# A Mamba-2 and expert layer: exponents masked by a second matmul, in a second-half stage regrouped by heads

### What does this kernel compute?

```python
xn = layernorm(x)
# branch 1: state-space mixer, 64 heads of 64 columns, state 128
z, xBC, dt = split(xn @ in_proj_w.T)
x, B, C = split(silu(causal_conv(xBC, taps=4)))
dt = softplus(dt + dt_bias); Adt = -exp(A_log) * dt
L = exp(segsum(Adt))                      # 0 above the diagonal
y = (C @ B.T * L) @ (x * dt) + exp(cumsum(Adt)) * (C @ state) + x * D
y = rmsnorm(y) * silu(z) * norm_w
out1 = y @ out_proj_w.T
# branch 2: 8 experts of width 1024, the best two for each token
h = silu(xn @ Wup[e] + bup[e])
out2 = sum(score[e] * (h @ Wdown[e] + bdown[e]) for e in top2)
return x + out1 + out2
```

### What does the change do?

It regroups the second half of the kernel. The up-projection of the experts goes to stage 2, between the half tiles of the convolution. Stages 3 and 4 become one: it takes 8 groups of 8 heads, and in each of them the 16 chunks, so 128 steps of 512 columns. A step computes its own decay matrices (27 contraction rows instead of 99) and uses them from SBUF, and the z of the step is computed a step ahead for 6 of the 8 groups. The causal mask enters the exponent by a second matmul, an identity times a matrix of 0 and -1e30, in the same PSUM accumulation; VectorE's clamp is gone, and ScalarE takes the exp from PSUM. D enters as a second matmul for each head with a diagonal matrix. The decay of the state goes from GpSimd to VectorE. Down-weights are gathered in four pieces instead of two, and the down-projection has one PSUM bank instead of three. The norm weights are applied where the gated rows are evicted, by four activations for each step, and no longer to the output weights in the last stage. The diff is cut to the loops and the parts that carry this.

```diff
     def phase2(self):
...
+        def ups(n):
+            if not U0 <= n < U1:
+                return range(0)
+            w = U1 - U0
+            return range(2 * NBLK * (n - U0) // w, 2 * NBLK * (n - U0 + 1) // w)
+
+        def mid(n):
+            if n == U0 - 1:
+                return [("t", 0)]
+            return [("h", u // 2) for u in ups(n - 1) if u % 2 == 1]
+
+        def post(n):
+            seq = [("t", 1)] if n == U0 - 1 else []
+            for u in ups(n):
+                if u + 2 < 2 * NBLK:
+                    seq.append(("t", u + 2))
+                seq.append(("u", u))
+            return seq + [("s", name) for name, at in small_at.items() if at == n]
+
...
+        def conv_set(n):
+            return n % 3 if n < N2 else n % 2
+
...
+            def up(u):
+                b, h = divmod(u, 2)
+                e.wait_ge(self.s_wl[h], 16 * (b + 1))
+                e.wait_ge(s_tev, 2 * b + 2)
+                if u == 0:
+                    e.wait_ge(s_cd, cd(N2 - 1, "cv0"))
+                if b >= 1:
+                    e.wait_ge(s_uh, u - 1)
+                bank = pb[5 + h]
+                e.matmul(bank[:, :], self.eqT[:, b:b + 1].broadcast_to([16, 128]),
+                         self.bup[:, h * 512:(h + 1) * 512], start=True, stop=False)
+                for k in range(KT):
+                    m = e.matmul(bank[:, :], xT[b % 2][:, k * 128:(k + 1) * 128],
+                                 wbuf[h][:, k * 512:(k + 1) * 512],
+                                 start=False, stop=(k == KT - 1))
+                m.then_inc(s_um, 1)
...
             for n in range(NHALF):
                 j, hf = divmod(n, 2)
                 if hf == 0:
                     e.wait_ge(self.s_wx[j % 3], 16 * (j // 3 + 1))
+                if set_user_before(n) is not None:
+                    e.wait_ge(s_cd, cd(set_user_before(n), "cv0"))
                 for b2 in range(2):
                     t0 = hf * HT + b2 * 512
                     for k in range(KT):
+                        m = e.matmul(pb[conv_bank(n, b2)][:, :],
                                      wx[j % 3][:, k * 128:(k + 1) * 128],
                                      self.xnT[:, k, t0:t0 + 512],
                                      start=(k == 0), stop=(k == KT - 1))
+                    if b2 == 0:
+                        for job in mid(n):
+                            run(job)
                 m.then_inc(s_xm, 1)
                 if n >= 2 and transposed(n - 2):
                     transposes(n - 2)
...
     def phase3(self):
...
+        def downs(k):
+            if k < D0 or k >= D1:
+                return range(0)
+            if k < NZ0:
+                w = NZ0 - D0
+                return range(DQ * (k - D0) // w, DQ * (k - D0 + 1) // w)
+            w = D1 - NZ0
+            return range(DQ + (NDU - DQ) * (k - NZ0) // w,
+                         DQ + (NDU - DQ) * (k - NZ0 + 1) // w)
+
...
+        def pool(e):
+            row = e.alloc_register("last_expert_row3")
+            e.reg_mov(row, EXP * 128 - 1)
+            for i in range(4):
+                e.dma_start(dl[i][24:27, :], self.one3_h).then_inc(s_one, 16)
+            for i in range(3):
+                e.dma_start(dr[i][0:24, :], self.negHE_h).then_inc(s_neg, 16)
+            for fs in (2, 3):
+                e.dma_start(wz[fs % 2][:, :], self.wz_h[fs]).then_inc(self.s_wz[fs % 2], 16)
+            for k in range(NI):
+                for n in downs(k):
+                    b, u = divmod(n - 1, 4)
+                    if n >= 1 and b + 1 < NBLK:
+                        e.wait_ge(s_dn, n)
+                        e.indirect_dma_start(
+                            self.wd_piece(u), None, self.wdn_h[u],
+                            bass.IndirectOffsetOnAxis(self.wi[:, b + 1:b + 2], 0),
+                            bounds_check=row, oob_is_err=False).then_inc(self.s_wd[u], 16)
+                if k % NCH == 0 and 3 <= k // NCH <= 6:
+                    fs = k // NCH + 1
+                    e.wait_ge(s_zm, NCH * (fs - 3))
+                    e.dma_start(wz[fs % 2][:, :], self.wz_h[fs]).then_inc(self.s_wz[fs % 2], 16)
+                if k == D1:
+                    e.wait_ge(s_dn, NDU)
+                    for h in range(2):
+                        e.dma_start(self.wbuf[h][:, :], self.wo_h[0, :, h * 8192:(h + 1) * 8192]
+                                    ).then_inc(self.s_wo[0], 16)
+
...
-            def decay(d):
-                c, r8 = divmod(d, 8)
-                n, dd = divmod(d, 2)
-                if r8 == 0:
-                    if c >= 1:
-                        e.wait_ge(s_gm, c)
-                    e.matmul(pb[5][:, 0:128], self.bct[:, c * CH:(c + 1) * CH],
-                             self.bct[:, T + c * CH:T + (c + 1) * CH],
-                             start=True, stop=True).then_inc(s_g, 1)
-                e.wait_ge(s_dl[(d // 4) % 4], 16 * (d // 16 + 1))
-                e.wait_ge(s_dr[n % 2], 16 * (n // 2 + 1))
-                if d >= 1:
-                    e.wait_ge(s_cl, d)
-                for b2 in range(2):
-                    c0 = dd * 1024 + b2 * 512
-                    m = e.matmul(pb[3 + b2][:, :], dl[(d // 4) % 4][:, :],
-                                 dr[n % 2][:, c0:c0 + 512], start=True, stop=True)
-                m.then_inc(s_dm, 1)
-
...
+            def decay(k):
+                e.wait_ge(s_dl[k % 4], 16 * (k // 4 + 1))
+                e.wait_ge(s_dr[k % 3], 16 * (k // 3 + 1))
+                if k >= 1:
+                    e.wait_ge(s_ex, k)
+                for b2 in range(2):
+                    e.matmul(pb[1 + b2][:, :], dl[k % 4][:, :],
+                             dr[k % 3][:, b2 * 512:(b2 + 1) * 512], start=True, stop=False)
+                    m = e.matmul(pb[1 + b2][:, :].rearrange("p (h l) -> p h l", h=4),
+                                 self.id16[:, :],
+                                 neg[:, :].unsqueeze(1).broadcast_to([128, 4, CH]),
+                                 start=False, stop=True)
+                m.then_inc(s_dm, 1)
+
...
+            def zgroup(k):
+                fs, c = divmod(k, NCH)
+                n = k - NZ0
+                e.wait_ge(self.s_wz[fs % 2], 16 * (fs // 2 + 1))
+                if n >= 1:
+                    e.wait_ge(s_zs, n)
+                for j in range(KT):
+                    m = e.matmul(pb[0][:, :], self.xnT[:, j, c * CH:(c + 1) * CH],
+                                 wz[fs % 2][:, j * 512:(j + 1) * 512],
+                                 start=(j == 0), stop=(j == KT - 1))
+                m.then_inc(s_zm, 1)
...
+            def yoff(k):
+                c = k % NCH
+                i = n_off(k)
+                e.wait_ge(s_p16, i + 1)
                 if i >= 1:
+                    e.wait_ge(s_e1, i)
+                e.matmul(pb[3][:, :], self.bct[:, T + c * CH:T + (c + 1) * CH],
+                         P16[i % 2][:, :], start=True, stop=True).then_inc(s_yo, 1)
+
...
+            def state(k):
+                c = k % NCH
+                i = n_state(k)
+                e.wait_ge(s_xd, i + 1)
+                if i >= 1:
+                    e.wait_ge(s_pa, i)
+                e.matmul(pb[4][:, :], btok[:, c * 128:(c + 1) * 128], Xd[i % 2][:, :],
+                         start=True, stop=True).then_inc(s_st, 1)
+
+            def ydiag(k):
+                e.wait_ge(s_m, k + 1)
+                e.wait_ge(s_x[k % 4], 16 * (k // 4 + 1))
+                e.wait_ge(s_di, k // NCH + 1)
+                if k >= 1:
+                    e.wait_ge(s_y, k)
+                for h in range(8):
+                    out = pb[5][:, h * PP:(h + 1) * PP]
+                    xh = xc[k % 4][:, h * PP:(h + 1) * PP]
+                    e.matmul(out, di[:, h * CH:(h + 1) * CH], xh, start=True, stop=False)
+                    m = e.matmul(out, Mt[k % 3][:, h * CH:(h + 1) * CH], xh,
+                                 start=False, stop=True)
+                m.then_inc(s_yd, 1)
+
...
+            def down(n):
+                b, u = divmod(n, 4)
+                e.wait_ge(self.s_wd[u], 16 * (b + 1))
+                if u == 0:
+                    e.wait_ge(s_hd[b % 2], 16 * (b // 2 + 1))
+                if n >= 1:
+                    e.wait_ge(s_de, n)
+                w = self.wd_piece(u)
+                for j in range(8):
+                    m = e.matmul(pb[6][:, :], hd[b % 2][:, j * 128:(j + 1) * 128],
+                                 w[:, j * 512:(j + 1) * 512], start=(j == 0), stop=(j == 7))
+                m.then_inc(s_dn, 1)
+
...
+            for k in range(NI):
+                c = k % NCH
+                d1, d2 = first_downs(k)
+                if k + 1 < NI:
+                    decay(k + 1)
+                if k + 1 < NCH:
+                    gram(k + 1)
+                if c >= 1:
+                    yoff(k)
+                if c < NCH - 1:
+                    state(k)
+                for n in d1:
+                    down(n)
```

(164 more changed lines are left out.)

1310 lines of the change are left out of this document (531 added, 779 removed), and 4 rows, old and new, of the table r.

### Where does the old version spend its time?

The page is one execution under the profiler, slowest core; times in us unless marked ns, Lnnn a source line. Parts: engine busy times, 40 slices in busy tenths (PEclk is TensorE's granted clock), DMA queues, the critical chain, the costliest instruction groups (busy, mean ns, idle before and its releaser), DMA issues. The chain is left out here.

```text
span 3132.2 us, 39614 instructions; the slowest of 8 cores (3103.8 to 3132.2 us)
## 1 busy us (share of the span) xinstructions
PE 2446.3 (78%) x13613; PEld 1163.2 (37%) x13613; DVE 1401.2 (45%) x1660; ACT 977.1 (31%) x1191; POOL 593.2 (19%) x448
## 2 busy tenths in 40 slices
PE   4778999795969997988899665666566463699999
PEld 2444444342434443433344232333233231244444
DVE  4443666442534433433334355545565362533332
ACT  3443444332434433433334243333343230000000
POOL 0000031000011111111111054544555340000000
PEclk9879999897989998999999888878888786899999
DMA  9431266347324556455753578888878859264441
GB/s 194 111 115 47 54 70 90 67 83 127 64 68 122 150 147 152 123 143 141 164 122 118 126 210 191 215 204 193 193 192 197 190 166 221 68 222 135 155 162 41
DMA packets 216321, 434.54 MB, mean 139 GB/s; under 512 B 112346, under 2 KB 129576, under 8 KB 202176
## 3 DMA queue, kind: packets, MB, share of 16 engines
q1 hardware_dynamic: 172848, 273.99, 29.2%
q0 software_dynamic: 43280, 158.01, 27.9%
HBM read 929.97 MB, written 142.68 MB: 342 GB/s over the span
## 5 line engine op out<-in xcount | busy, mean ns | idle before, releaser
L1514 PE MATMUL psumAll<-wbuf,hd 128*128 128x512 bf16 x1248 | 348.9, 430 | 297.0 <-DMA wbuf<-wtab,wi 250.6
L624 PE MATMUL psumAll<-xnTb,wx 128*128 128x512 bf16 x2176 | 489.4, 384 | 2.3 <-PEq L387 2.3
L1831 PE MATMUL psumAll<-wo,ygc 128*128 128x512 bf16 x2048 | 454.5, 383 | 42.0 <-DVE wo L1754 28.2
L1215 PE MATMUL psumAll<-wz,xnTb 128*128 128x512 bf16 x1536 | 362.9, 387 | 7.9 <-DVE z L1318 7.9
L1831 PEld LDWEIGHTS psumAll<-wo,ygc 128*128 128x128 bf16 x2048 | 200.2, 98 | 295.7 <-issue 69.5
L624 PEld LDWEIGHTS psumAll<-xnTb,wx 128*128 128x128 bf16 x2176 | 213.0, 99 | 253.1 <-issue 16.6
L1514 PEld LDWEIGHTS psumAll<-wbuf,hd 128*128 128x128 bf16 x1248 | 126.0, 107 | 464.3 <-issue 368.6
L1175 PE MATMUL psumAll<-wbuf,xT 128*128 128x512 bf16 x1248 | 293.3, 390 | 0.0
L764 DVE SCALAR_TENSOR_TENSOR cacc<-psumAll,convw_s,cacc 128x1023 f32<-128x1023 f32 (+2 forms) x204 | 260.8, 1278 | 11.0 <-issue 0.4
L1215 PEld LDWEIGHTS psumAll<-wz,xnTb 128*128 128x128 bf16 x1536 | 152.0, 99 | 198.6 <-issue 22.8
L1245 ACT ACTIVATE Mt<-e 128x1024 bf16<-128x1024 f32 x128 | 135.0, 1057 | 268.7 <-DVE e L1303 151.7
(11 more groups left out here) (219 smaller groups left out, 2793.4 us busy)
## 6 DMA issues: line engine op xcount, KB each, us to landing
mg<-Mt SPq DMA_DIRECT2D x64, 512.0 KB, 4.7
Mb<-mg SPq DMA_DIRECT2D x64, 512.0 KB
ys<-yst SPq DMA_DIRECT2D x39, 512.0 KB
wx<-wx POOLq DMA_DIRECT2D x34, 512.0 KB
xt<-x SPq DMA_DIRECT2D x16, 1024.0 KB, 7.7
wz<-wz POOLq DMA_DIRECT2D x8, 2048.0 KB, 27.6
xg<-xgst SPq DMA_DIRECT2D x64, 256.0 KB
xc<-xg SPq DMA_DIRECT2D x64, 256.0 KB
```

Of the source, the lines that this page charges most:

```text
L624: m = e.matmul(pb[(n % 3) * 2 + b2][:, :], wx[j % 3][:, k * 128:(k + 1) * 128], self.xnT[:, k, t0:t0 + 512], start=(k == 0), stop=(k == KT ...
L1215: m = e.matmul(job_bank(("z", n))[:, :], self.xnT[:, k, tt * 128:(tt + 1) * 128], wz[fs % 2][:, k * 512:(k + 1) * 512], start=(k == 0), st ...
L1514: m = e.matmul(pb[5 + n % 3][:, :], hd[b % 2][:, j * 128:(j + 1) * 128], wbuf[u // 2][:, c:c + 512], start=(j == 0), stop=(j == 7))
L1831: m = e.matmul(pb[n % 4][:, :], ygc[t % 3][:, j * 128:(j + 1) * 128], wo[s][:, j * 512:(j + 1) * 512], start=(j == 0), stop=(j == 31))
```

### What were the times without the change?

| | |
|---|---|
| time, median of 3 runs | 3338.42 us (3136.33 to 3357.56) |
| the profiled execution | 3133.75 us, span 3132.2 us on the slowest core |
| span of the other cores | 3103.8 to 3132.1 us |
| PE busy | 2446.3 us (78%), 13613 matmuls |
| DVE busy | 1401.2 us (45%) |
| ACT busy | 977.1 us (31%) |
| POOL busy | 593.2 us (19%) |
| mean granted TensorE clock | 0.893 of full speed (2.4 GHz) on this core |
| DMA | 434.54 MB, mean 139 GB/s |
| first and last matmul start, stage 2 (L624) | 296.6 to 874.3 us |
| stage 3 (z, L1215) | 907.0 to 1768.6 us |
| stage 4 (down, L1514) | 1819.9 to 2568.3 us |
| stage 5 (output, L1831) | 2616.9 to 3126.5 us |

### Faster or slower?

The kernel after took 3006.79 us in the median of 4 runs (2985.94 to 3097.53), beside 3237.64 us (3136.33 to 3357.56) for the kernel before. The profiled execution took 3017.19 us against 3133.75.

A forecast was written before the change was run, and what follows sets the result against it. PE was to bind throughout once stages 3 and 4 became one stream. From 3134 us, stage 2 adds 386, the fused stage saves 640 and the output stage 15: 2865, plus 55 for latencies and clock, 2920 us; range 2820 to 3070.

The forecast's parts named there:

- the three steps: Changes forecast against 3134 us: stage 2 plus 386, fused stage minus 640, output stage minus 15, giving 2865 us.
- the 55 us added for latencies: Whole kernel: 55 us added to the sum of 2865 for semaphore latencies and a lower clock in the denser stream.
- 990 instead of 604: Stage 2 with the up-projection: some 920 us of PE, and with waits in the denser routing part 990 us, not 604.
- the allowance: Stage 2: waits in the denser routing part, which take it from some 920 us of PE to 990 us.
- 1070 were forecast: Fused stage: 936 us of steps, perhaps 70 of down-weight waits, 60 of start and drain; about 1070 instead of 1710.
- 48 steps without z at 5.5 us and 80 with z at 8.4 us: Fused stage: steps without z held by VectorE, those with z by PE at a clock of 0.93, together 936 us.
- held by VectorE: Fused stage, steps without z: VectorE sets their length, about 5.5 us each.
- 70 us of waits for down-weights: Fused stage: waits for down-weights where the expert changes, costing perhaps 70 us.
- start and drain: Fused stage: its start and drain, 60 us of the forecast total of about 1070.
- The sum of matmuls: Fused stage, full-clock rates: z 333, down 271, exponents with mask 111, state and output 52, heads 61, transposes 28; 856 us.
- a GpSimd queue that issues gathers between its vector work: Old stage 4: down-projections wait 250.6 us for gathered weights that one GpSimd queue issues between its vector work.
- the mask matmul: Fused stage: second matmul of the exponents, counted within the 111 us of PE for exponents with the mask matmul.

### Why the direction was right and the size was not

**The main cause.** The change is faster (ratio 0.956, 0.944 to 0.968) because PE no longer stands still for the down-weights. The kernel before idled 250.6 us for them in a stage of 810 us; in the changed kernel, where the down-projections lie between the matmuls of z and of the state, no wait of PE names them on any core. Two runs price the transfers. With the weights moved only once, the kernel before fell from 3125.5 to 2989.2 us, 136 us; the same edit to the changed kernel took 45 us from its fused stage. So about 90 us of transfers are hidden. With nothing moved the kernel before still had 78 to 137 us of waits, by core, for these gathers; in the changed kernel no wait names them. The filled stage also ran at a higher granted clock, 0.98 in its long part where the old stage 4 had 0.80: the same 1248 down-projection matmuls kept PE busy for 304.4 us instead of 348.9. Against this stands what the change newly loses in stage 2, below, and 55 us more of busy PE in all.

**The forecast and its sum.** The forecast was 2920 us, with a range of 2820 to 3070, against 3134 before; the runs behind the ratio took 2986 to 3017 us (mean 3000, and 3137 before). That is inside the range, but of a gain of 214 us only 137 came. In the profiled executions, as means of the 8 cores, the convolution of stage 2 went from 579 to 1055 us from its first to its last matmul, 476 more where 386 were forecast. From there to the first matmul of the output projection it took 1114 us instead of 1725, 612 less where 640 were forecast. The output projection fell from 513 to 499 us, 14 where 15 were forecast. So the three steps together missed by 119 us, 90 of them in stage 2, and the 55 us added for latencies covered about half. The metric is the slowest core, and it is now 45 us above the mean of the cores where it was 12 before; that is 33 us more of the shortfall.

**Wrong: the size of stage 2's waits.** The failed step was the term "990 instead of 604" for the stage that takes in the up-projection: 920 us of PE and 70 of waits. It took 1081 us (1055 from the first to the last matmul of the convolution and the 26 that followed in the kernel before), 91 too many. PE's work was not more than forecast: on the slowest core it was busy for 899 of 1085 us, so it stood still for 186. Two causes are priced.

- One buffer for the transposed hidden rows. Its store of 256 KB lands in 3.2 us, but in 25 to 33 us where 4 to 5 MB of gathered weights move meanwhile; ScalarE waits for it in order, and PE waits for ScalarE, 43 to 66 us by core. With a second buffer stage 2 took 41 us less and the kernel had a ratio of 0.938. In the part from the first up-projection on it took 829 us, against 859 to 867 in five kernels with one buffer, so some 33 us are the buffer's, and the rest is within what executions differ by.
- 32 scatters of single words, now issued within 40 us. With 28 of them left out stage 2 took 43 us less. The part before the first up-projection took 153 us, against 181 to 188 in four kernels with all of them, so 28 to 35 us are theirs. Issuing four for each half tile, instead of sixteen for two, gained nothing (196 us in that part, ratio 0.954).

The waits for up-weights, 48 to 60 us by core, were inside the allowance. The two causes are some 65 of the 91 us; the rest is not traced, and a kernel with both edits was not run.

**The fused stage: near by luck.** This is the stage that holds z, the decay matrices, the state and the down-projections. It was forecast that PE would bind it, and in the 96 steps with z this came true: PE is busy for 678 of 705 us in a stretch of them. The total, 1100 us with start and end where 1070 were forecast, came from errors that cancel. The forecast counted 48 steps without z at 5.5 us and 80 with z at 8.4 us, 936 us; the kernel has 32 and 96, which at these prices are 982 us. On the slowest core, by the starts of the exps, a step took 6.9 us without z and 8.5 us with it, 1036 us in all. The steps without z were to be held by VectorE; in a stretch of them PE was busy for 145 of 179 us and VectorE for 113, so VectorE's own work did not set them. On the other side stood 70 us of waits for down-weights, and no wait names these; what is left for start and drain is 64 us, where 60 were forecast. The sum of matmuls, 856 us at the full-clock rate, was about 6% low: with the weight transfers taken away PE was busy for 907 of 950 us on one core at a clock of 0.99.

**Half right: why PE waited.** That PE waits for gathered down-weights in the kernel before was right. I had put it to a GpSimd queue that issues gathers between its vector work. With that vector work left out 225.1 us of waits stayed, on a core that had 228.2 with it, and the kernel took 3095.9 us; without the loads of the decay matrices 215.8 us stayed, of 250.6, and it took 3087.0, both against 3125.5. The bytes at a change of expert are what costs most. The rest is left by elimination to the way from the last reader over the gather's issue to its landing; no run shows it alone.

**Too dear by half: the mask matmul.** It was priced at its full length, 55 us for 256 matmuls. Without it the fused stage fell by 28 us. For these 28 us the second matmul frees VectorE of a clamp that took 156 us of its time, and for which PE waited 23.2 us before. The fused stage with the clamp was not run, so which of the two is cheaper there is not shown.

### What carries over to other kernels?

When two stages are merged to fill idle time, list the small transfers on which an in-order engine waits (a single store buffer, the eviction behind it) and ask which large transfer will now be in the queues beside them: the big wait goes, and waits of up to 27 us appear behind stores that else land in 3. A second buffer of 256 KB brought some 33 us here, leaving out 256 matmuls 28. Prices for waits should be taken from the stage with its new traffic, not from the old one. And the steps of each kind should be counted from the loop: a total that comes out right can hide two wrong terms.

### What did the runs show of the hardware that was not expected?

While scatters of 128 single words each are under way, TensorE slows, with nothing that the profile shows it to wait for. The timeline of PE in the changed kernel on core 7 while 32 of them are issued:

```profile
361.01 0.59 PE L783 MATMUL psumAll<-xnTb,wx 128*128 128x512 bf16 x1 [3.04 <-issue]
364.48 0.58 PE L783 MATMUL psumAll<-xnTb,wx 128*128 128x512 bf16 x1 [2.88 <-issue]
367.93 0.59 PE L783 MATMUL psumAll<-xnTb,wx 128*128 128x512 bf16 x1 [2.86 <-issue]
371.37 0.59 PE L783 MATMUL psumAll<-xnTb,wx 128*128 128x512 bf16 x1 [2.86 <-issue]
```

One matmul every 3.4 us, where one follows another after 0.217 us; the weight loads between them start at 362.72, 366.22 and 369.66 us, so PE starts an instruction every 1.7 us. It lasts 44 us on this core. The idle time named issue was 33 to 36 us on the four cores of one die and 0 to 16 us on the other (12 to 29 and 0 to 6 in three other kernels with the same scatters), and 0 on all eight with 28 scatters fewer. The DMA view of the stretch from 360 to 380 us has one queue:

```profile
q0 software_dynamic: 131, 0.11, 77.0%
```

This is the queue of the scatters and of GpSimd's other transfers. It moved 0.11 MB in 131 packets, and they took 77% of the time of the 16 DMA engines. The Trainium skill ("Runtime: NRT & Kernel Launch", section on instruction fetch mechanics) says that each engine's sequencer fetches its instructions by a DMA queue of its own. That the scatters hold up this fetch is not shown: no packet of an instruction queue starts in these 20 us, and PE goes on at an even pace. What slows it stays open.

GpSimd's vector work slowed VectorE's operations with two SBUF inputs: 1468 ns beside it, 693 ns without, for the same 128x1024 bf16 product. A sum of the same size with one input from PSUM took 1212 ns beside it and 1216 without. The Trainium skill ("GPSIMD Engine Reference", section Specifications) states that GpSimd shares its SBUF interfaces with VectorE and contends with instructions of two SBUF inputs; these rows agree.
